# Seven rounds of first maxima, and the stretch between attention and experts regrouped by halves

## What was changed

Seven rounds at the start: PE makes both maxima's score tiles of a query quarter, then both pieces of the projections, where it alternated them. The zero fill of the routed buffer goes out in four pieces between the scaling steps. Behind the attention the fillers (`keep_clock`) go. The last attention output is turned and copied by halves in two banks; the second item's normalised rows are turned and modulated by halves, three quarters of them by ACT and one by DVE. POOL makes the pick matrices of tiles 0 to 3 (DVE did), and PE runs their products ahead of the transposes of the second item. DVE's small steps on the gates are reordered, and expert 1's rows are loaded before expert 0's.

```diff
-        H2_BANKS = ((0, 1), (0, 7))
+        H2_BANKS = ((0, 1), (0, 1), (0, 7), (2, 3))
...
-            for e in range(E):
+            for e in [1, 0] + list(range(2, E)):
...
-            pool.dma_start(routed_dram.rearrange("(p e) d -> p e d", p=P),
-                           zeros_row[:].unsqueeze(1).to_broadcast([P, E, D + TAGS])).then_inc(routed_zero, 16)
             for pair in range(1, SENT):
                 scale_out(pair)
-
-            for k in range(NT // 2):
+                if pair < SENT - 1:
+                    quarter = slice((pair - 1) * E // 4, pair * E // 4)
+                    pool.dma_start(routed_dram.rearrange("(p e) d -> p e d", p=P)[:, quarter],
+                                   zeros_row[:].unsqueeze(1).to_broadcast([P, E // 4, D + TAGS])).then_inc(routed_zero, 16)
+
+            def power(k):
 
                 ts = slice(2 * k, 2 * k + 2)
                 pool.wait_ge(var2_done, k + 1)
                 nc.gpsimd.tensor_tensor(rstd[:, ts], rstd[:, ts], minus_half[:, ts],
                                         ALU.pow).then_inc(rstd2_done, 1)
                 pool.wait_ge(rstd2_done, k + 1)
-            pool.wait_ge(routed_zero, 16)
+
+            power(0)
+            power(1)
+            pool.wait_ge(masks_done, 3)
+            pool.wait_ge(place_taken, 1)
+            for t in range(TB):
+                nc.gpsimd.tensor_scalar(picks[:, t], slot_no[:], g_one[:, 4, t:t + 1], None,
+                                        ALU.is_equal).then_inc(picks_by_pool, 1)
+                pool.wait_ge(picks_by_pool, t + 1)
+            power(2)
+            power(3)
+            pool.wait_ge(routed_zero, 64)
...
-            act.wait_ge(aT_done, 1)
-            nc.scalar.copy(attnT[3], bank[0][:]).then_inc(aT_by_act, 1)
+            for half in range(2):
+                act.wait_ge(aT_done, half + 1)
+                nc.scalar.copy(attnT[3][:, half * D:(half + 1) * D], bank[2 * half][:, 0:D]).then_inc(aT_by_act, 1)
+            act.wait_ge(cols_saved, 1)
+
+            def modulate_half(half, c):
+                act.wait_ge(h2T_done, DC * (half + 1) + c + 1)
+                nc.scalar.activation(h2T[:, 1, c, half * D:(half + 1) * D], bank[H2_BANKS[2 + half][c]][:, 0:D],
+                                     ACT.Identity, bias=h2_cols[:, 0, 1, c:c + 1],
+                                     scale=h2_cols[:, 1, 1, c:c + 1]).then_inc(h2T_by_act, 1)
+
+            modulate_half(0, 0)
+            modulate_half(0, 1)
+            modulate_half(1, 0)
...
             for t in (TB + 2, TB + 3):
                 last = nc.scalar.copy(xres[:, t, :], bank[X1_BANK[t]][:, 0:D])
             last.then_inc(x1_by_act, 1)
-            act.wait_ge(cols_saved, 1)
-            act.wait_ge(h2T_done, DC + 1)
-            nc.scalar.activation(h2T[:, 1, 0, :], bank[H2_BANKS[1][0]][:], ACT.Identity, bias=h2_cols[:, 0, 1, 0:1],
-                                 scale=h2_cols[:, 1, 1, 0:1]).then_inc(h2T_by_act, 1)
...
             number_tokens(0)
-            bound_tokens(0)
+            sum_gates(0)
+            tag_gates(0)
...
             norm_pair(3)
             normalise_pair(2)
+            bound_tokens(0)
             normalise_pair(3)
-            modulate_columns(1, 1)
+            dve.wait_ge(h2T_done, DC * B + DC)
+            nc.vector.tensor_scalar(h2T[:, 1, 1, D:2 * D], bank[H2_BANKS[3][1]][:, 0:D], h2_cols[:, 1, 1, 1:2],
+                                    h2_cols[:, 0, 1, 1:2], ALU.mult, ALU.add).then_inc(h2T_by_dve, 1)
+            choose(1)
+            sum_gates(1)
+            number_tokens(1)
             dve.wait_ge(masks_done, 3)
-            pick(0, TB)
-            choose(1)
-            weigh(1)
-            number_tokens(1)
             pick(TB, TB + 1)
+            pick(TB + 1, TB + 2)
+            tag_gates(1)
             bound_tokens(1)
-            for t in range(TB + 1, NT):
-                pick(t, t + 1)
+            pick(TB + 2, TB + 3)
+            pick(TB + 3, TB + 4)
...
+                halves = 1 + b
                 for t in range(TB):
+                    half = t * halves // TB
                     pe.wait_ge(h2_norm, TB * b + t + 1)
                     for c in range(DC):
-                        last = nc.tensor.transpose(bank[H2_BANKS[b][c]][:, t * P:(t + 1) * P],
+                        at = t * P - half * D
+                        last = nc.tensor.transpose(bank[H2_BANKS[2 * b + half][c]][:, at:at + P],
                                                    h2[:, TB * b + t, c * P:(c + 1) * P], ident[:])
-                        if t == TB - 1:
+                        if (t + 1) % (TB // halves) == 0:
                             last.then_inc(h2T_done, 1)
...
                     max_scores(0, n, i)
+                for i in range(PAIRS):
...
             for n in range(AHEAD):
                 for i in range(PAIRS):
                     max_scores(1, n, i)
+                for i in range(PAIRS):
...
-            transpose_attn(3, 0)
+            for half in range(2):
+                for q in range(2 * half, 2 * half + 2):
+                    last = nc.tensor.transpose(bank[2 * half][:, q % 2 * P:(q % 2 + 1) * P], attn[:, 3, q, :], ident[:])
+                last.then_inc(aT_done, 1)
             wo_tile(TB + 3, 0)
             pe.wait_ge(xg_done, NT)
-            pe.wait_ge(aT_by_act, 1)
             for t in range(TB, NT):
+                pe.wait_ge(aT_by_act, 1 + (t - TB) // 2)
                 if t >= TB + 2:
                     add_residual(t)
                 wo_tile(t, 1).then_inc(wo_done, 1)
-            keep_clock(2, to=0)
-            pe.wait_ge(var2_done, NT // 2)
-            keep_clock(2, to=0)
+
+            def pick_first(b):
+
+                for t in range(b * TB, (b + 1) * TB):
+                    if b == 0:
+                        pe.wait_ge(picks_by_pool, t + 1)
+                    else:
+                        pe.wait_ge(picks_by_dve, t - TB + 1)
+                    for c in range(DC):
+                        last = nc.tensor.matmul(bank[4 + c][:, 0:CAP], h2[:, t, c * P:(c + 1) * P],
+                                                picks[:, t, :], start=(t == 0), stop=(t == NT - 1))
+                return last
+
+            pe.wait_ge(h2_done, 1)
+            pe.wait_ge(x1_done, 3)
+            pick_first(0)
+            pe.wait_ge(gate_sub, 1)
+            pe.wait_ge(place_taken, 1)
             transpose_h2(1)
-            pe.wait_ge(gate_sub, 1)
-            keep_clock(1, to=2)
-            pe.wait_ge(h2T_by_act, 1)
+            pe.wait_ge(h2T_by_act, 3)
             pe.wait_ge(h2T_by_dve, DC + 1)
             logits(1)
             turn_logits(1)
             pe.wait_ge(x1_by_act, 1)
             turn_h2_back(1)
-
-            def pick_first(b):
-
-                for t in range(b * TB, (b + 1) * TB):
-                    pe.wait_ge(picks_by_dve, max(t - TB, -1) + 2)
-                    for c in range(DC):
-                        last = nc.tensor.matmul(bank[4 + c][:, 0:CAP], h2[:, t, c * P:(c + 1) * P],
-                                                picks[:, t, :], start=(t == 0), stop=(t == NT - 1))
-                return last
-
-            pe.wait_ge(h2_done, 1)
-            pe.wait_ge(h2_norm, NT)
-            pick_first(0)
-            pe.wait_ge(gate_sub, 2)
-            pe.wait_ge(slots_done, 1)
             count(1)
...
-            keep_clock(2, to=0)
```

More of the change, by code:

```diff
@@ L282, in adaln_attention_moe_kernel @@
             sem, ("wo_scaled", "cols_in", "cols_done", "cols_saved"))
-        picks_by_dve, first_by_dve, first_by_act = map(
-            sem, ("picks_by_dve", "first_by_dve", "first_by_act"))
+        picks_by_pool, picks_by_dve, first_by_dve, first_by_act = map(
+            sem, ("picks_by_pool", "picks_by_dve", "first_by_dve", "first_by_act"))
         expert_marked, x1_by_act = map(sem, ("expert_marked", "x1_by_act"))
@@ L1004, in choose, with sum_gates @@
                 link(nc.vector.tensor_scalar(number, best, -float(CAP), float(E * CAP), ALU.mult, ALU.add))
-            def weigh(b):
-                _, _, exps, top, total, _, _, _, _, gate = of_batch(b)
+            def sum_gates(b):
+                _, _, exps, top, total, _, _, _, _, _ = of_batch(b)
                 dve.wait_ge(gate_exp, b + 1)
@@ L1010, in weigh, with tag_gates @@
                 nc.vector.tensor_reduce(top, exps, AX_X, ALU.max).then_inc(exps_taken, 1)
+            def tag_gates(b):
+                _, _, _, top, total, _, _, _, _, _ = of_batch(b)
                 dve.wait_ge(exps_taken, 2 * b + 2)
@@ L1077, in modulate_columns @@
                 dve.wait_ge(h2T_done, DC * b + c + 1)
-                nc.vector.tensor_scalar(h2T[:, b, c, :], bank[H2_BANKS[b][c]][:], h2_cols[:, 1, b, c:c + 1],
+                nc.vector.tensor_scalar(h2T[:, b, c, :], bank[H2_BANKS[0][c]][:], h2_cols[:, 1, b, c:c + 1],
                                         h2_cols[:, 0, b, c:c + 1], ALU.mult, ALU.add).then_inc(h2T_by_dve, 1)
@@ L1085, in _ @@
```

(4 more changed lines are left out.)

## The program it belongs to

```python
h = _layernorm(x) * (1 + ca) + sa
x = x + ga * attention(h)            # 2 x 512 tokens, 256 wide, 32 query heads of 8, 8 key heads, rotary, softmax
h = _layernorm(x) * (1 + cb) + sb
x = x + gb * moe(h)                  # top-1 gate over 8 experts, 128 places each, 256 -> 1024 -> 256, gelu

logits = h @ w_gate
mask1 = one_hot(argmax(softmax(logits)), E)
locations1 = cumsum(mask1, axis=0) - mask1       # place of a token in its expert, in order of tokens
mask1 = mask1 * (locations1 < capacity)
```

## The kernel as it stood

| what | value |
|---|---|
| time, median of 3 | 305.97 us (305.6 to 306.82) |
| profiled execution, its own time | 306.42 us |
| span of the profiled execution | 304.7 us |
| mean granted TensorE clock | 0.992 of full speed |
| PE busy | 288.2 us, 95% |
| DVE busy | 213.8 us, 70% |
| ACT busy | 167.6 us, 55% |
| POOL busy | 105.2 us, 35% |
| projections (L1186), idle of PE just before them | 0.9 us, 0.8 of it behind ACT's copy at L716 |
| exponentials' scores (L1300), idle of PE just before them | 2.5 us, 1.6 of it behind the shift rows' DMA |
| start of the second item's gate logits (L1376), in the timeline | 230.02 us |
| fillers and clock keepers (L1155) | 28 instructions, 16.1 us busy |

### One profiled run, no edit

The page is one execution under the profiler, slowest core; times in us unless marked ns, Lnnn a source line. Parts: engine busy times, 40 slices in busy tenths (PEclk is TensorE's granted clock), DMA queues, the critical chain, the costliest instruction groups (busy, mean ns, idle before and its releaser), DMA issues.

```text
span 304.7 us, 4732 instructions
## 1 busy us (share of the span) xinstructions
PE 288.2 (95%) x1703; PEld 150.5 (49%) x1703; DVE 213.8 (70%) x340; ACT 167.6 (55%) x330; POOL 105.2 (35%) x120
## 2 busy tenths in 40 slices
PE   7999999999999999899999999999999989999990
PEld 3543323334333343233333333343466889999980
DVE  7678879997989999889899999716876033222321
ACT  1134347888788887787787788777415111112100
POOL 6229700658267999301001001003034522223331
PEclk9999999999999999999999999999999999999996
DMA  6933630257985847757427624429106195001100
GB/s 203 321 74 101 203 95 24 71 129 258 322 248 165 253 128 236 207 157 241 161 95 209 196 66 147 158 55 347 34 2 210 54 277 194 27 31 37 34 29 29
DMA packets 29184, 44.39 MB, mean 146 GB/s; under 512 B 5541, under 2 KB 19141, under 8 KB 29034
## 3 DMA queue, kind: packets, MB, share of 16 engines
q1 hardware_dynamic: 26602, 36.10, 38.1%
q0 software_dynamic: 2560, 8.01, 8.5%
HBM read 31.52 MB, written 11.94 MB: 143 GB/s over the span
## 4 chain that ended last, share of the span: by engine, by line
PE 79%; DMA 6%; DVE 5%; issue 3%; ACT 3%; POOL 2%; SPq 0%; POOLq 0%; DVEq 0%; ACTq 0%
PE bank L1300 18%; PE bank L1328 18%; PE max_pair L1287 10%; PE bank L1587 8%; PE max_pair L1572 8%; DMA sb_qx<-sb_shift_rows 4%; PE max_pair L1155 4%; PE bank L1186 2%; DVE sb_negmax L903 2%; ACT sb_probs L769 2%; PE max_pair L1349 1%; PE bank L1209 1%; PE bank L1306 1%; DMA routed_scratch<-sb_experts,sb_slot_i 1%; PE bank L1356 1%
## 5 line engine op out<-in xcount | busy, mean ns | idle before, releaser
L903 DVE TENSOR_REDUCE sb_negmax<-max_pair 128x2 f32<-128x1024 f32 x128 | 151.2, 1220 | 16.3 <-PE max_pair L1287 15.7
L769 ACT ACTIVATE sb_probs<-bank 128x512 f32<-128x512 f32 x250 | 130.5, 603 | 26.4 <-PE bank L1300 26.3
L1300 PE MATMUL bank<-sb_qx,sb_kx 64*128 64x512 f32 x250 | 87.2, 465 | 2.5 <-DMA sb_qx<-sb_shift_rows 1.6
L1328 PE MATMUL bank<-sb_probs,sb_vx 128*18 128x512 f32 x512 | 67.4, 598 | 0.6 <-ACT sb_probs L769 0.3
L1300 PEld LDWEIGHTS bank<-sb_qx,sb_kx 64*128 64x128 f32 x250 | 36.2, 184 | 64.2 <-ACT sb_probs L769 55.3
L1287 PE MATMUL max_pair<-sb_kx,sb_qx 62*128 62x512 f32 x256 | 57.7, 432 | 0.6 <-DVE sb_negmax L903 0.4
L586 POOL TENSOR_TENSOR sb_experts<-sb_attn 64x512 f32<-64x512 f32 x6 | 7.7, 1287 | 77.5 <-DMA sb_attn<-rec_scratch 77.4
L1287 PEld LDWEIGHTS max_pair<-sb_kx,sb_qx 62*128 62x128 f32 x256 | 25.7, 185 | 17.0 <-issue 7.8
L811 ACT ACTIVATE sb_late<-max_pair 128x512 f32<-128x512 f32 x16 | 9.6, 597 | 43.5 <-PE max_pair L1572 43.5
L1572 PE MATMUL max_pair<-sb_attn,sb_experts 128*128 128x128 f32 x256 | 29.8, 275 | 0.6 <-DVE sb_attn L1109 0.6
L1572 PEld LDWEIGHTS max_pair<-sb_attn,sb_experts 128*128 128x128 f32 x256 | 29.5, 192 | 1.0 <-issue 0.8
(11 more groups left out here) (194 smaller groups left out, 247.8 us busy)
## 6 DMA issues: line engine op xcount, KB each, us to landing
sb_experts<-w_in SPq DMA_DIRECT2D x16, 1024.0 KB, 5.8
sb_qx<-qx_scratch SPq DMA_DIRECT2D x30, 128.0 KB, 3.6
qx_scratch<-sb_experts POOLq DMA_DIRECT2D x2, 1024.0 KB, 5.0
sb_kx<-kx_scratch SPq DMA_DIRECT2D x30, 64.0 KB, 3.8
qx_scratch<-sb_experts POOLq DMA_DIRECT2D x3, 512.0 KB, 4.5
o_scratch<-sb_o_sbuf SPq DMA_DIRECT2D x6, 256.0 KB, 2.1
routed_scratch<-sb_experts POOLq DMA_DIRECT2D x1, 1040.0 KB, 7.3
sb_probs<-routed_scratch SPq DMA_DIRECT2D x8, 130.0 KB, 2.6
```

The costliest lines, as they stand in the source:

```text
L769: nc.scalar.activation(probs[:, j % 2, i, :], tile_bank[n][:], ACT.Exp, scale=SCALE).then_inc(tile_taken, 1)
L903: nc.vector.tensor_reduce(negmax[:, g % 2, :, i, j], max_pair[n % 2][:], AX_X, ALU.max, negate=True).then_inc(slot_taken, 1)
L1300: nc.tensor.matmul(tile_bank[n][:], kx[rows_h, g % SLOTS, j * P:(j + 1) * P].bitcast(F32R), qx[rows_h, g % SLOTS, i // HALVES, :].bitcast( ...
L1328: last = nc.tensor.matmul(o_bank[32 * i:32 * i + WIDE, :], vx[:, at:at + WIDE], probs[:, j % 2, i, :], start=(j == 0 and g % 2 == 0), stop ...
```

## Measured

The edit saved 1.1% of the run time.

The changed kernel takes 303.45 us (median of 5, 303.22 to 304.0); the kernel before, measured beside it, 306.65 us (5 runs). The ratio is 0.9892, with a 95% interval of 0.9866 to 0.9919: 1.1% faster, 3.3 us. Measured once more in another session it took 303.25 us beside 306.67, ratio 0.9882 (0.9856 to 0.9908). Medians and ranges are over all executions of a kernel; the ratios leave out the slow ones, which took over 1.5% longer than the fastest of the same kernel.

A forecast was written before the change was run, and what follows sets the result against it. PE bounds the kernel until about 218 us and from 247 us, the second batch's chain from norm to reload between them. 305.97 - 2.2 - 0.4 - 0.1 = 303.3 us, 8 times in 10 between 301.9 and 305.1.

The forecast's parts named there:

- The logits start 1.5 us earlier, without fillers and by halves: Behind the attention: halved transposes and copies, no fillers, 256-column modulations start the second logits near 228.5, not 230.02 us.
- The count need not stand behind the first picks, and the slots come 2.2 us earlier in all: Second batch's chain: first picks move into the norm's gap, 1.4 us more, about 0.8 goes back; slots near 233.3, not 235.46.
- Loading expert 1's rows first saves 0.38 us: Reload before the experts: loading expert 1's rows first saves one issue, 0.38 us; scatters, loads and experts follow unchanged.
- The start trades places only; 0.1 us: First rounds: PE is the limit, its work is the same and its waits move with it; counted as 0.1 us.
- The zero fill in four pieces is off the path: Zero fill of the routed buffer: splitting it in four pieces is off the path, with no gain counted.
- The rival, a clock that falls while PE waits for the reloaded rows: Before the experts: PE idles some 3 us, not 2; a lower clock over 7.15 us ends near 310 us; slower overall 0.08.
- 2.6 us forecast for the stretch: From the attention's end to the experts: 2.2 us from earlier slots plus 0.4 us from loading expert 1's rows first.

## Looking back

### Why the prediction was right, and where it was right by luck

The forecast was 303.3 us against 305.97 (2.7 us gained); measured were 303.45 us against 306.65, ratio 0.9892 (0.9866 to 0.9919), 3.3 us gained. The gain has two causes of like size. One is the shorter chain behind the attention, from the end of the attention to the last scatter of rows: 19.12 us in the trace where it was 21.40. With the first rounds and the zero fill as changed, but that stretch as it was, the kernel took 305.27 us (ratio 0.9935), 2.0 us below the kernel before, so 1.3 to 1.6 us of the gain are the stretch's (1.2 us either way, by the intervals). The other is the new order of the first rounds: 0.9 us when it is the only edit (ratio 0.9970, 0.8 us either way), 1.6 to 1.9 us when it alone is undone (0.9945, 1.4 us either way), 1.0 to 1.45 us in the traces. The zero fill in pieces gave nothing when it was the only edit (1.0010); that it and the new order together gave 2.0 us is at the edge of what the noise allows, and stays open. The step that failed is the start's: its new order had been counted as 0.1 us. That 303.3 met 303.45 is luck in part: the kernel before took 0.7 us more in the measurement than the figure that the sum started from, and the gain was 0.6 us larger than forecast.

- **"The logits start 1.5 us earlier, without fillers and by halves": right.** From the start of the last attention transposes to the logits: 11.28 us before (230.02 - 218.74), 9.83 us after (226.78 - 216.95), 1.45 us less.
- **"The count need not stand behind the first picks, and the slots come 2.2 us earlier in all": right.** From the same mark to the slots (each row's place in the buffer) 16.72 us became 14.45 us, 2.27 us less: 1.45 us at the logits and 1.30 from the logits to the count, with 0.48 given back between the count and the slots, where 0.8 had been counted. The sum's own terms, 1.5 + 1.4 - 0.8, give 2.1 and not the 2.2 that it used. With the picks' products put back behind the turning of the rows, and fillers in their gap, the scatter came 1.29 us later.
- **What that step left out: the picks are also the filler.** It took the 3.43 us of fillers for pure hold-up. With the picks put back late and nothing in the gap where PE waits for the norm, PE idled 1.62 us, the granted clock was 0.57 of full speed over the next 3 us and 0.50 over the 3 after, and the kernel took 306.98 us (ratio 0.9982), as long as the kernel before. Two fillers in the gap kept the clock at 1.00 in the profiled execution; that kernel took 305.46 us (ratio 0.9958), and its last scatter, behind the late count, came 1.29 us later than in the changed kernel. The 1.95 us of picks' products took the fillers' place, but not in full: the mean clock of an execution was 0.987 or less in 4 of 75 of the kernel before, in 5 of 11 of the changed one, and in 11 of 12 with the gap left open. In the changed kernel those five took 302.14 to 303.85 us and the other six 301.82 to 304.0, so its fallen clock cost nothing that the times show. TensorE: Matmul & The Clock Gate, in the Trainium skill, "What's actually happening", says that the throttled state is the default and activity releases it. The windows agree in the lower level, 0.50 after idle time, and show that the picks' products do not secure the upper one in each execution.
- **"Loading expert 1's rows first saves 0.38 us": right for the step, and given back ahead of it.** From the landing of the last scatter to the transposes of those rows it took 2.61 to 2.74 us in the four traces with the old order of loading and 2.08 to 2.11 us in five with the new one, 0.5 us or more less. But the last scatter took 2.37 to 2.87 us to land in those four and 3.43 to 3.60 us in those five, so that the way from its issue to the transposes went from 5.11 to 5.48 us to 5.54 to 5.69 us. Why it landed later is open. In the two other traces with the new order the clock had fallen, and PE came to the rows late enough not to wait for them (5.12 and 5.19 us).
- **"The start trades places only; 0.1 us": wrong, 1.0 to 1.45 us.** The step was that PE's work is the same and so its time. The work is the same and the time is not: with four score products in a row and then both pieces of the projections, a round took 2.57 us and not 2.97, with half the changes between products on 62 rows and on 128. From the first maxima to the first exponentials it was 21.09 to 21.12 us in all three traces with alternating order and 19.64 to 20.08 us in all eight with the new one. The new order alone, in the kernel before, gave ratio 0.9970 (0.9943 to 0.9997). The Trainium skill, TensorEngine Tiling (Array Packing), "Key Properties", says that changing the tiling mode drains the engine; the traces fit that, at some 0.2 us for each change saved (0.40 us for the two of a round's four). No run separates a drain from other costs of alternating.
- **"The zero fill in four pieces is off the path": right for the time, wrong for the trace.** In the profile before, the whole fill (1,040 KB, issued at 122.54 us) ran beside the shift rows of one group, which then took 5.71 us to land and held PE for 1.14 us; with the fill in quarters that wait is gone from every profile, and with the whole fill it is in all four, at 0.76 to 2.19 us. Yet the quarters alone gave ratio 1.0010 (0.9987 to 1.0033), and the whole fill back in the changed kernel gave 303.65 us, ratio 0.9879. The execution of that last kernel whose wait was seen took 304.39 us, so the wait may come in some executions only; why it does not show in the median stays open.
- **The rival, a clock that falls while PE waits for the reloaded rows: not in the changed kernel.** The forecast had PE idle there for 3 us instead of 2; the changed kernel's first trace shows 1.96 us instead of 0.78, and its second, where the clock had fallen before, no wait. The clock was 1.00 behind it in both, and the experts ran in 52.62 and 52.33 us, against 52.35 before. With the picks put back late it did fall there once, after 1.91 us of idling: 0.50 over 3 us, and 54.00 us for the experts. In the changed kernel it fell in the norm's stretch, and not in each execution: 0.51 and 0.50 from 228 to 234 us in one profile, 1.00 in another, at a cost of 0.5 us to the last scatter.

So 2.6 us forecast for the stretch were 1.3 to 1.6 us by time and 1.80 us between the two traces, and the 0.9 to 1.35 us that the start gave beyond its 0.1 filled the hole. The total was right because two mis-sized terms cancelled.

### What to carry to other kernels

Before fillers are taken out, ask what will keep the engine busy in their place: here useful products did it in part, and the same kernel with those products elsewhere lost all its gain. Where the order is free, try grouping products that use the array differently: a round of four such changes took 0.40 us longer here than one of two. A wait that one profile shows, and that an edit removes, is worth nothing until the median moves.

### What the runs showed that was not expected

- Two maxima's products in a row took 0.66 us for four instructions, against 0.42 us for each two when alternating (chain of waits), and two pieces of the projections 1.95 us against twice 1.05; per round 0.84 + 2.10 - 0.66 - 1.95 = 0.33 us, and 0.40 us by the starts of a round. Half the changes are gone, two of four, so each one saved is worth some 0.2 us.
- The tighter rounds let small steps of DVE fall beside GpSimd's. The timeline of the kernel after:

```profile
32.62 1.15 DVE L936 CAST sb_negparts<-sb_negmax 128x16 fp32r<-128x16 f32 x1
33.80 0.63 DVE L938 TENSOR_TENSOR sb_negparts<-sb_negmax,sb_negparts 128x16 f32<-128x16 f32 x1
...
32.47 1.27 POOL L569 TENSOR_TENSOR sb_experts<-sb_experts 64x512 f32<-64x512 f32 x1
33.80 0.60 POOL L570 CAST sb_experts<-sb_experts 64x512 fp32r<-64x512 f32 x1
```

  The two DVE steps took 0.20 and 0.17 us before; each now ends with the GpSimd instruction that began before or with it (33.77 and 33.74 us; 34.43 and 34.40). The transposes behind the second step waited 0.29 us for it. In four of the eight traces with the new order the second step took 0.63 us and the first rounds 20.08 us; in the other four it took 0.17 or 0.18 us and the first rounds 19.64 to 19.67 us. In both cases DVE's step and GpSimd's start at the same time to 10 ns, and 0.44 us goes with which of them waits. The timeline of the changed kernel's second profile has the other outcome:

```profile
35.00 0.18 DVE L938 TENSOR_TENSOR sb_negparts<-sb_negmax,sb_negparts 128x16 f32<-128x16 f32 x1
...
35.00 0.65 POOL L570 CAST sb_experts<-sb_experts 64x512 fp32r<-64x512 f32 x1
```

  That is part of why the rounds gave 1.0 to 1.45 us and not seven times 0.40. Another part is that PE now runs into DVE's maxima: it waits 0.41 and 0.63 us for them, where it waited 0.76 and 0.44 us for ACT before. SBUF — State Buffer, in the Trainium skill, "SBUF: two separate sides", describes a port pair that DVE and GpSimd lock for a whole instruction; the trace agrees.
- A wait of 2.19 us in the middle of the attention was followed by a granted clock of 0.92 over 10 us and 0.97 over the next 28, at one whole fill; waits of 1.14 and 1.16 us in the same place left it at 1.00.
